# Order of the attention unit: V's burst at the end of TensorE's unit, turned maxima behind the exponentials on ScalarE

### What is the reference?

```python
x = x + layernorm(attn(layernorm(x), Wq, Wk, Wv))
x = x + layernorm(moe(layernorm(x), router_w, w_fc, w_proj))

def attn(content, Wq, Wk, Wv):
    Q, K, V = ((content @ W).reshape(b, n, 16, 16) for W in (Wq, Wk, Wv))
    scores = einsum('bqhd,bkhd->bhqk', Q, K) / sqrt(16)
    alpha = softmax(scores)                 # over all 1024 keys
    alpha = where(tril, alpha, 0)           # masked only behind the softmax
    return einsum('bhqk,bkhd->bqhd', alpha, V).reshape(b, n, d)
```

### What does the change do?

On TensorE the burst with V moves from the head of the unit to its end, and the unit's second chunk goes ahead of the turned maxima. A burst's place within eight units moves from (4, 7, 9) to (5, 7, 10), and what hangs on it (the copy of the bank, the turn and the norm) moves with it. The order in which the ring's banks are handed out follows TensorE's. On ScalarE the copy of the turned maxima moves behind the unit's exponentials.

```diff
-        BURST_IN_8 = (4, 7, 9)
+        BURST_IN_8 = (5, 7, 10)
...
                 out += chunks[:1]
+                out += chunks[1:]
                 out += [("maxima", p - back, hl) for hl, back in due(at_m, k) if live(p, back)]
-                out += chunks[1:]
...
                     for i in tail(at_gate, p, k):
                         exp_gate(i)
-                    for hl, back in due(at_m, k):
-                        if not live(p, back):
-                            continue
-                        h = GH * (p - back) + hl
-                        act.wait_ge(s_mtp, h + 1)
-                        wait_pos(act, s_ex, h)
-                        nc.scalar.copy(mT[MROW:MROW + MR, :],
-                                       bk(turn_bank(hl, p - back))[MROW:MROW + MR, 0:P]).then_inc(s_mtc, 1)
                     for c, back in due(at_chunk, k):
...
                         nc.scalar.activation(et_sb[b % NET][:, hl, :], bank, ACT.Exp).then_inc(s_expB, 1)
+                    for hl, back in due(at_m, k):
+                        if not live(p, back):
+                            continue
+                        h = GH * (p - back) + hl
+                        act.wait_ge(s_mtp, h + 1)
+                        wait_pos(act, s_ex, h)
+                        nc.scalar.copy(mT[MROW:MROW + MR, :],
+                                       bk(turn_bank(hl, p - back))[MROW:MROW + MR, 0:P]).then_inc(s_mtc, 1)
...
                         ins.then_inc(s_T4, 1)
-                    pieces(p, u, k)
                     todo = due(at_chunk, k)
                     chunk(p, u, *todo[0])
...
                         ins.then_inc(s_S, 1)
+                    for c, back in todo[1:]:
+                        chunk(p, u, c, back)
                     for hl, back in due(at_m, k):
...
                                          start=True, stop=True).then_inc(s_mtp, 1)
-                    for c, back in todo[1:]:
-                        chunk(p, u, c, back)
+                    pieces(p, u, k)
```

### What did one profiled run look like?

One profiled execution on the slowest core, in us unless ns is written; L12 is line 12 of the kernel. 1 busy time (PEld: TensorE's weight loads), 2 busy tenths in 40 slices (PEclk: granted clock), 3 DMA queues, 4 the chain that ended last, 5 costly groups with the idle time before them and its releaser, 6 DMA issues.

```text
span 1495.5 us, 28704 instructions
## 1 busy us (share of the span) xinstructions
PE 1389.6 (93%) x9774; PEld 829.9 (55%) x9775; DVE 902.5 (60%) x1710; ACT 806.5 (54%) x1757; POOL 624.6 (42%) x749
## 2 busy tenths in 40 slices
PE   6888999999999999999999987999999999999990
PEld 3444333333333333333333334999999999999980
DVE  4587888888888898889988978741111111111115
ACT  4554777778788888888788885311111111111114
POOL 3234444544455544544455522333333333333325
PEclk9999999999999999999999998999999999999995
DMA  3665732112220223113232233666666666666647
GB/s 124 161 160 133 254 43 43 24 21 43 43 43 7 38 43 43 27 17 43 43 45 56 80 120 121 173 175 184 187 183 176 179 180 180 188 184 175 178 113 228
DMA packets 100406, 166.85 MB, mean 112 GB/s; under 512 B 12400, under 2 KB 67568, under 8 KB 100304
## 3 DMA queue, kind: packets, MB, share of 16 engines
q1 hardware_dynamic: 86672, 146.87, 36.8%
q0 software_dynamic: 13632, 18.69, 7.8%
HBM read 130.76 MB, written 34.77 MB: 111 GB/s over the span
## 4 chain that ended last, share of the span: by engine, by line
PE 73%; DVE 16%; issue 5%; POOL 2%; ACT 2%; DMA 2%; SPq 0%; POOLq 0%; DVEq 0%; ACTq 0%
PE ps L1277 17%; PE ps L1293 16%; PE ps L1177 12%; PE ps L1335 11%; DVE negmax L1793 9%; PE ps L1149 9%; PE ps L1142 2%; PE ps L1105 2%; DVE wfc L1767 1%; POOL wfc L878 1%; PE ps L1266 1%; POOL x L740 1%; DMA arena<-qk_parts 1%; ACT yx L893 1%; PE ps L1114 1%
## 5 line engine op out<-in xcount | busy, mean ns | idle before, releaser
L1793 DVE TENSOR_REDUCE negmax<-ps 128x1 f32<-128x1024 f32 x512 | 605.5, 1216 | 112.8 <-PE ps L1335 112.6
L986 ACT ACTIVATE wfc<-ps 128x512 f32<-128x512 f32 x768 | 430.3, 597 | 136.5 <-PE ps L1149 130.1
L1038 ACT ACTIVATE wfc<-ps 128x512 f32<-128x512 f32 x142 | 84.8, 597 | 423.5 <-PE ps L1277 423.5
L1277 PEld LDWEIGHTS ps<-yx,wfc 128*128 128x128 f32 x2272 | 265.8, 193 | 3.9 <-issue 0.6
L1277 PE MATMUL ps<-yx,wfc 128*128 128x128 f32 x2272 | 267.1, 276 | 0.0
L1293 PE MATMUL ps<-arena,wfc 128*128 x1136 | 257.2, 379 | 0.1
L800 POOL TENSOR_TENSOR wfc<-wfc,causal 128x512 f32<-128x512 f32 x128 | 162.4, 1269 | 227.2 <-issue 97.9
L866 POOL DMA_INDIRECT expert_out<-wfc,rt x71 | 112.8, 1589 | 299.9 <-DVE wfc L1729 289.3
L1293 PEld LDWEIGHTS ps<-arena,wfc 128*128 128x128 f32 x1136 | 210.4, 190 | 26.2 <-issue 0.6
L1335 PE MATMUL ps<-arena 96*128 96x512 bf16 x704 | 212.2, 383 | 12.6 <-DVE negmax L1793 9.1
L1149 PE MATMUL ps<-arena 120*128 120x512 bf16 x528 | 193.1, 386 | 2.7 <-ACT wfc L986 1.6
(11 more groups left out here) (212 smaller groups left out, 1270.7 us busy)
## 6 DMA issues: line engine op xcount, KB each, us to landing
wfc<-in_L_ffn_w_fc SPq DMA_DIRECT2D x71, 1024.0 KB, 5.3
arena<-qk_parts SPq DMA_DIRECT2D x132, 128.0 KB, 5.5
qk_parts<-x SPq DMA_DIRECT2D x32, 384.0 KB, 2.8
arena<-in_L_ffn_w_proj SPq DMA_DIRECT2D x8, 1024.0 KB, 8.3
wfc<-qk_parts SPq DMA_DIRECT2D x60, 128.0 KB, 5.1
expert_out<-rt SPq DMA_DIRECT2D x3, 1408.0 KB, 11.3
yx<-in_L_attn_content SPq DMA_DIRECT2D x8, 512.0 KB, 4.3
x<-in_L_attn_content SPq DMA_DIRECT2D x1, 4096.0 KB, 15.4
```

The source lines that it names most:

```text
L986: nc.scalar.activation(et_sb[b % NET][:, hl, :], bank, ACT.Exp).then_inc(s_expB, 1)
L1038: nc.scalar.activation(hidT[s][:, 4 * hf:4 * hf + 4, :], bk(1 + hf).rearrange("p (c t) -> p c t", c=4), ACT.Gelu).then_inc(s_ge, 1)
L1277: ins = nc.tensor.matmul(bk(1 + hf)[:, c * P:(c + 1) * P], w1[s][:, kc * FF + (4 * hf + c) * P:kc * FF + (4 * hf + c + 1) * P], xsT[:, kc, :],
L1793: nc.vector.tensor_reduce(negmax[:, hl % 2, i:i + 1], ps[:, 2 * (k % 2):2 * (k % 2) + 2, :], AX.XY, ALU.max, negate=True).then_inc(s_max, 1)
```

### What were the times without the change?

| what | value |
|---|---|
| time, median of 3 runs | 1498.85 us (1496.71 to 1498.89) |
| span of the profiled execution (its own time is not given apart from it) | 1495.5 us |
| TensorE matmul, busy in the span | 1389.6 us (93%) |
| VectorE, busy in the span | 902.5 us (60%) |
| ScalarE, busy in the span | 806.5 us (54%) |
| GpSimd, busy in the span | 624.6 us (42%) |
| mean granted TensorE clock | 0.980 |

### What was predicted before the run?

TensorE and VectorE were taken to bound attention together. The terms 8.7 + 5 - 3 - 1 gave about 10 us less, 1489 us, with a range of 1476 to 1503 us.

### Did it help?

The kernel now needs 1.0% less time.

The kernel became faster: 1482.18 us (median of 4 runs, 1481.17 to 1485.65) against 1498.37 us for the kernel before (1496.71 to 1498.89, the same chip), 16.2 us less; the ratio is 0.990, with a 95% interval of 0.9888 to 0.9911. The profiled executions span 1483.9 us after and 1495.5 us before, 11.6 us apart: the first maximum (L1793) starts 1.6 us later (63.8 us after the span's start, not 62.2) and the stretch from the start of the last maximum to the end is 0.9 us longer (641.2 us, not 640.3), while the stretch between the first and the last maximum is 14.2 us shorter. So the gain is made in the attention units. The profiled execution after is the slowest of its four (1485.65 us), so the spans lie closer together than the medians.

The account below looks back on a forecast made before the run.

Parts of the forecast that it names:

- The copies: VectorE's 32 bank copies, 22 us, now right behind their burst, fall into time VectorE waited anyway; a quarter, 5 us, saved.
- The wait at the change of halves: In attention, the second burst's wait on TensorE for VectorE's bank copy should go: minus 8.7 us over 16 groups.
- ScalarE's order: In attention, exponentials no longer stand behind the turned maxima; nothing showed TensorE idle for that, so zero was counted.
- VectorE standing for the end of the burst: Ahead of each bank copy VectorE waits for the burst's end, about 0.1 us each: 3 us lost.
- the strongest way to a slower kernel: Copies hold VectorE, delaying maxima and scores: 32 times 0.6, 19 us; kernel at 1509 us; slower given 0.20.
- The later last norm: At the end of attention the last norm comes a unit later: some 1 us lost.

### Why was the prediction right in sum and wrong in its terms?

The forecast was 10 us less, 1489 us; measured were 16.2 us less, 1482.2 us, inside the range. The sign and the bounds held, and so did the mechanism of the copies, which was forecast as the smaller gain. The firmest gain, a wait of TensorE, brought nothing of its own, and two more terms were wrong. That the sum came near is in part luck: what was counted too high for the wait stood in for what was counted too low for the copies and for the order.

In what follows a unit is the work on 128 queries of one head, timed from the start of one maximum (VectorE, L1793) to the next; a burst is a run of TensorE's matmuls with V (L1177); a chunk is a matmul of the transposed scores, and the ring is the three PSUM banks that chunks and turned maxima share, one after the other. The attention's units come in 16 groups; the last ten of them also carry layer norm work on VectorE.

**The main cause, as measured.** After the change VectorE's copies of the burst's bank (L1767, 32 of 0.69 us) come right behind their burst, and most of them fall into the hole that the burst leaves on VectorE. With the whole change but the copies one unit later the kernel took 1501.9 us: 19.7 us more, and the whole gain is gone. Not all of that is the copies' own: in the traces the stretch from the first to the last maximum grew by 17.5 us, of which 10.7 are the copies', 3.8 may be those of TensorE's turn of the copy (L1322), which then followed it closely, and 3.2 fell where TensorE's clock was at 1.2 GHz. Through the change this stretch had become 14.2 us shorter. The other part of the gain is the new order around the turned maxima. In a group without layer norm work the change saves 1.85 us: the two copies account for 1.20, and the new order by itself, with the bursts left where they were, saved 0.61. The new place of the bursts pays only together with that order: with the bursts moved alone the kernel took 1511.4 us, with ScalarE's order added 1496.5, and with TensorE's and the ring's order added as well, the whole change, 1482.2.

**The copies, forecast as 5 us saved.** The mechanism was right and the term mis-sized: a quarter of the copies' 22 us was taken to be saved, and it was about half. Before, units with a copy took 1.74 us and their like without one 1.14, so each of the 28 copies ahead of the last maximum cost 0.60 us, 16.8 in all; the trace of the kernel before could have shown that. After the change 18 of them cost nothing: a unit with burst and copy takes 1.90 us where one with a burst alone takes 1.91. The other ten, the second copies in the groups with layer norm work, still cost 0.60 us each, so 10.8 us were saved. The parts don't simply add up, however: the copies alone in their burst's unit, on the kernel before, brought 9.5 us.

**The wait at the change of halves, forecast as 8.7 us saved.** This step failed. The second half's first burst on TensorE waited for VectorE's copy of the bank. The wait is gone from the profile, but it was worth nothing beyond the copy's own 0.60 us, which the term before already counts. With the copies alone moved it fell from 8.7 to 0.7 us, and the unit with the waiting burst stayed at 2.21 us, while the unit with the copy lost 0.60, and so did the unit of the other copy, for which no burst waited. A unit with a burst and no such wait took the same 2.21 us before. So one delay was seen on two engines and counted twice.

**ScalarE's order, counted as zero.** This step failed too. It was judged on the kernel before, where the profile has only about 2 us of TensorE idle time ahead of the chunks (L1149) for ScalarE's sake, and not on the order of events after the move. Behind a burst the ring is empty, and a copy of turned maxima that stands ahead of the exponentials held ScalarE idle for 1.08 us in a unit of the fifth group, in the later part with a chunk ready; the units with maxima took 1.95 us, not 1.14. The two orders together (ScalarE's, and TensorE's with the ring's) are worth 29.2 us once the bursts have moved, and 5.9 us if they have not.

**VectorE standing for the end of the burst, forecast as 3 us lost, and the strongest way to a slower kernel, 0.6 us for each copy.** Neither came: the trace after names no idle time ahead of L1767. The maximum of the unit ends at about the time of the burst (275.39 and 275.21 us after the span's start in a unit of the fifth group), so there was nothing to stand for. Where a copy still cost 0.60 us, in the groups with layer norm work, it was for another reason: VectorE was late there, and in each of the ten TensorE waited 0.62 us for its maximum.

**The later last norm, forecast as 1 us lost.** The stretch from the start of the last maximum to the end is 0.9 us longer in the profiled executions, but that is no proof of the term: the last norm (L1785) ends only 0.3 us later in this stretch (82.9 us, not 82.6), the experts' first matmul (L1277) starts 3.6 us earlier, and from there to the end it takes 4.5 us longer. No run tests it alone, and why the experts took longer stays open.

**Not foreseen: what is missing in the ten groups with layer norm work.** There a whole group gained 0.40 us, not 1.85. Two things are seen: the second copy still costs its 0.60 us, and VectorE's L1577 takes 0.84 us longer. Other units moved as well, so this is not a full account. VectorE's small L1577, part of the layer norm's variance, stands behind GpSimd's L779, which spreads the turned maxima. How long depends on where the two meet: 0.89 us before, 1.34 with the order alone, 1.14 with the bursts moved alone, 1.73 with the whole change, and 0.17 with the bursts moved and ScalarE's order. With the layer norm's statistics and variance one unit earlier the kernel took 1473.3 us, 8.9 less; since the statistics moved too, the share of L1577 is not shown apart. The Trainium skill, "SBUF — State Buffer", section "Who interferes with whom", has a rule for this: VectorE's `tensor_scalar` can take a port pair that it shares with GpSimd, and whichever issues second "fully blocks" until the first is done. The trace agrees: L1577 took 0.17 us alone, 1.73 beside L779 and 0.76 beside L800, GpSimd's causal mask, and ended 0.02 to 0.03 us behind each. Where it took 0.17 us with the bursts moved and ScalarE's order, L779 began 0.07 us behind it.

### What carries over to other kernels?

Put a small instruction where its engine waits anyway: right behind the burst that starves it, not in the next unit, where that engine sets the pace. Before a wait in the profile is counted as gain, compare the unit that holds it with its like without it; if both take the same, the wait adds nothing, and what it waited for may already be counted on another engine. When work is moved, check every in-order queue around it for an instruction that now stands ahead of ready work, and keep the order in which a ring's buffers are taken the same as that in which they are freed.

### What was not expected of the hardware?

An instruction of VectorE on 128 x 2 elements, 0.17 us by itself, took 1.73 us while GpSimd ran a `tensor_tensor` of 1.89 us, whereas `bn_aggr` on the same engine, begun 0.01 us after that GpSimd instruction, took 0.15 us as ever. So with the new order around the turned maxima alone, on TensorE and ScalarE, while VectorE's and GpSimd's own lists stayed as they were, that instruction became 0.45 us longer (0.89 to 1.34) in each of ten groups; with the whole change it became 0.84 us longer.
